# A four-layer transformer block on one core: initial loads reordered, the preparation cut into pieces of layer 0's first slot

## The chip, the core and the metric

The kernel runs on one core of a Trainium2 chip. The core has TensorE (matrix products, results in PSUM, eight banks), VectorE, ScalarE, GpSimd and SyncE (which here only issues copies), each with an instruction stream of its own, and 16 DMA engines. Streams are ordered against each other by semaphores alone. The metric is the device time of one execution in microseconds (us).

## What is computed

Four sequences `x` of 512 tokens by 128 channels go through four transformer layers. Each has self attention (16 heads of 8 channels), cross attention to 77 context tokens, and a feed-forward part, with layer norms that a condition vector modulates. Layer 0, the one that matters here, attends within windows of 64 tokens (rolled by 32) and keeps only the 16 best of 77 scores in its cross attention:

```python
qkv = jnp.roll(h @ w_qkv + b_qkv, -SHIFT, axis=1)            # windows of 64
attn = jax.nn.softmax(scores, axis=-1)
...
top_s, top_i = jax.lax.top_k(scores, TOPK)                   # cross attention of layer 0
attn = jax.nn.softmax(top_s, axis=-1)
```

The modulation is `silu(cond) @ w_ada + b_ada` (layer 1: `cond @ W + b`), 27 chunks of 128 columns over all layers, 9 of them layer 0's. Layer 1 has a self-attention mask of 512x512 and a context mask, layer 2 a context mask, layer 3 normalises its context.

## The kernel before

The host packs all weights into one array `wpack` (128 rows, 8960 columns), the modulation weights into `ada_w` (3456 columns), the biases into `cols`. In SBUF these are `W` (name weights in the trace), `ADA` (it shares the tile probs) and `COL` (columns). A batch of `x` is four tiles of 128 tokens in `xr` (part of room).

**Loads** (L332, L334). SyncE issues ten copies that all count on the semaphore `loaded`, then the four batches of `x`, then constant rows for the stacked keys. ScalarE, TensorE and VectorE each begin with a wait for all ten.

**Preparation.** TensorE makes the 27 modulation chunks and six products of biases with output weights, transposes the normalised context, and makes each layer's context keys `ck` and values `cv` (two and eight instructions per layer, since float32 operands take two). VectorE makes the masks for the context, copies modulation into the table `VEC` (vectors), splits each layer's context keys into three bfloat16 parts `kcp` and copies the values out. SyncE stacks the parts into `KC` (ctx_keys_stacked), twelve copies a layer (L351). All layers use one buffer `kc32` and one `kcp`, so VectorE waits for the twelve copies of a layer before it makes the next layer's parts. Last come layer 1's self mask (`MB`, self_bias; L1508 to L1516), its transposes on TensorE (L946) with four products for the row flags, and their way out (`MBT`, `ROPEQ`; L1520, L1522).

**Layer 0** runs in slots: slot s treats the self attention of batch s, the top-16 cross attention of batch s - 1, the end of batch s - 2, and the front (norm, query and key products, values) of batch s + 1. Slot -1 thus holds only the front of batch 0. A slot is cut into points p = 0, 1, 2, ..., and each engine's stream is written point by point, so that what stands at an earlier point is issued earlier on every engine. Within a slot:

- points 0 to 6: four blocks of window scores (32 products each) for the maxima, `minus_max` on VectorE; 8, 9: the maxima in three parts and their transposes; 10, 11: the next batch's front.
- 12, 14, 16, 18: the score blocks again, with an Exp on ScalarE each (L753). 19, 21, 23, 25: the value products in four quarters, of 64 or 32 columns. 27: the next batch's values.
- 27 to 37: division by the sums (RECIPROCAL at L1575), output product, residual, norm, and the cross attention's query.

Queries and keys are split into three bfloat16 parts and stacked by 24 copies of 64 KB on SyncE per batch (L368: `QS`, q_stacked, and `KS`, k_stacked, of which twelve each), the cross queries by 12 more (to room). The first score block of a slot waits for the 24. The names M0, M1 and `BANK_...` are PSUM banks; in slot 0 the banks 0 to 5 are free of layer 0's work, since no batch is at its cross attention yet.

**Layers 1 to 3** follow in slots of their own and start when layer 0's sequences are all done.

## Time and profile before

| what | value |
|---|---|
| median of 3 runs | 1866.88 us (1864.38 to 1871.68) |
| the profiled execution | 1873.56 us |
| its span in the trace | 1871.5 us |
| TensorE busy | 1421.5 us, 76% |
| VectorE busy | 1132.1 us, 60% |
| ScalarE busy | 928.6 us, 50% |
| GpSimd busy | 503.6 us, 27% |
| read from HBM | 9.10 MB |

The shares are means over stages that differ much. The trace is therefore read by windows and by the timeline of its first 210 us. In a row of the timeline the brackets tell how long the engine was idle before the instruction, and what ended that. Engines are PE (TensorE), PEld (its weight loads), DVE (VectorE), ACT (ScalarE), POOL (GpSimd), SP (SyncE); a q behind the name is the engine's queue of copies.

### The profile page before, as it was taken

The page shows a single profiled execution, that of the slowest core. Times are in us where ns is not written, and L with a number is a line of the kernel's source. Part 1 is how long each engine was busy: PE and PEld are TensorE (multiplying, and loading weights), DVE is VectorE, ACT ScalarE, POOL GpSimd, SP SyncE. Part 2 cuts the span into 40 slices and gives each one's busy share as a digit, 9 for nine tenths or more (in the row PEclk, how much of TensorE's full clock was granted, in tenths as well). Part 3 has the DMA queues.
Part 4 walks back from the last instruction along what each step waited for, and adds up shares of the span by engine and source line. Part 5 has one row for each costly group of instructions (what it writes and reads, how often), then busy time and mean ns, then how long its engine had stood idle before and what let it go on. Part 6 is the DMA issues. An engine that isn't in the chain of part 4 may idle for free.

```text
span 1871.5 us, 29505 instructions
## 1 busy us (share of the span) xinstructions
PE 1421.5 (76%) x10550; PEld 624.8 (33%) x10550; DVE 1132.1 (60%) x4006; ACT 928.6 (50%) x1711; POOL 503.6 (27%) x642
## 2 busy tenths in 40 slices
PE   4125567676664479999999989999999898998745
PEld 3113445453231123333333333333333333333212
DVE  2422768695662587776757676777677767662221
ACT  0002445363551025646666766666666666676422
POOL 2011333232244530523231423233232323201100
PEclk9655565657766579999999999999999999999766
DMA  5123221201000110202020202121111212101010
GB/s 194 41 34 41 29 38 23 32 3 18 1 1 22 36 37 3 57 17 43 12 46 6 53 12 49 19 40 26 34 33 27 37 23 38 22 8 28 11 19 6
DMA packets 62306, 56.93 MB, mean 30 GB/s; under 512 B 25147, under 2 KB 57883, under 8 KB 61720
## 3 DMA queue, kind: packets, MB, share of 16 engines
q1 hardware_dynamic: 49488, 40.82, 11.5%
q0 software_dynamic: 12672, 14.23, 4.2%
q8 instruction: 83, 1.36, 0.3%
q14 instruction: 63, 0.52, 0.1%
HBM read 9.10 MB, written 1.05 MB: 5 GB/s over the span
## 4 chain that ended last, share of the span: by engine, by line
PE 40%; DVE 9%; issue 8%; ACT 6%; POOL 4%; DMA 3%; SPq 1%; POOLq 0%; DVEq 0%
PE PS L913 36%; PE PS L954 4%; DMA room<-room 3%; DVE minus_max L1567 3%; ACT hidden L703 2%; POOL room L648 2%; DVE cross_minus_max L1718 1%; DVE out_normed L1547 1%; ACT probs L696 1%; DVE ctx_keys_stacked L1564 1%; ACT x_normed L684 1%; POOL x_normed L582 1%; POOL room L586 1%; ACT h_channels L684 1%; DVE stats L1535 1%
## 5 line engine op out<-in xcount | busy, mean ns | idle before, releaser
L696 ACT ACTIVATE probs<-PS 128x512 f32<-128x512 f32 x768 | 450.1, 595 | 334.1 <-PE PS L913 328.2
L1567 DVE TENSOR_REDUCE minus_max<-PS 128x1 f32<-128x512 f32 x512 | 347.1, 687 | 202.3 <-PE PS L913 200.1
L913 PE MATMUL PS<-room 128*128 128x512 bf16 (+1 forms) x776 | 286.2, 383 | 5.3 <-DVE minus_max L1567 4.0
L913 PE MATMUL PS<-probs,values 128*32 128x256 f32 (+1 forms) x4096 | 278.2, 373 | 2.6 <-ACT probs L753 2.5
L500 POOL TENSOR_TENSOR rstd<-ve,minus_half 128x4 f32<-128x4 f32 x48 | 49.2, 1026 | 815.5 <-DVE ve L1542 815.0
L1564 DVE CUSTOM_DVE_ANT_0 ctx_keys_stacked<-PS,self_bias 128x512 bf16<-128x512 f32 x256 | 172.2, 689 | 87.6 <-PE PS L913 85.1
L703 ACT ACTIVATE hidden<-PS 77x512 f32<-77x512 f32 x192 | 114.0, 594 | 79.1 <-PE PS L913 78.5
L913 PEld LDWEIGHTS PS<-probs,values 128*32 128x32 f32 (+1 forms) x4096 | 88.4, 123 | 151.1 <-issue 94.7
L913 PE MATMUL PS<-k_stacked,q_stacked 48*64 48x64 bf16 (+1 forms) x704 | 92.5, 287 | 55.2 <-DMA k_stacked<-qk_parts 24.5
L913 PE MATMUL PS<-ctx_keys_stacked,room 128*128 128x154 bf16 (+1 forms) x640 | 74.1, 240 | 66.8 <-DVE cross_minus_max L1718 31.9
L1718 DVE TENSOR_REDUCE cross_minus_max<-PS 128x4 f32<-128x308 f32 x192 | 90.8, 473 | 45.0 <-PE PS L913 41.9
L913 PE MATMUL PS<-out_channels,weights 128*128 128x512 f32 x184 | 106.8, 693 | 14.8 <-ACT probs L810 9.2
L913 PEld LDWEIGHTS PS<-room 128*128 128x128 bf16 (+1 forms) x776 | 78.1, 103 | 118.2 <-ACT probs L696 39.3
L913 PE MATMUL PS<-room,ctx_keys_stacked 128*77 128x512 bf16 x192 | 83.1, 433 | 30.1 <-ACT hidden L703 24.5
L573 POOL TENSOR_SCALAR room<-room 128x616 f32<-128x616 f32 x32 | 56.5, 1767 | 182.8 <-DVE room L1669 182.8
L913 PE MATMUL PS<-q_stacked,k_stacked 52*64 52x64 bf16 (+1 forms) x704 | 88.2, 280 | 16.7 <-ACT probs L753 8.6
L913 PE MATMUL PS<-self_bias_t,identb 128*128 128x512 bf16 x256 | 97.2, 380 | 0.0
L954 PE MATMUL PS<-ident,out_normed 128*128 128x128 f32 x288 | 53.6, 316 | 54.5 <-DVE out_normed L1547 44.6
L913 PEld LDWEIGHTS PS<-ctx_keys_stacked,room 128*128 128x128 bf16 (+1 forms) x640 | 33.1, 105 | 156.3 <-DVE cross_minus_max L1718 78.8
L913 PE MATMUL PS<-k_stacked,weights 128*128 128x512 bf16 x192 | 77.8, 405 | 9.2 <-DVE minus_max L1564 5.2
L1575 DVE RECIPROCAL recip<-PS 128x32 f32<-128x32 f32 x64 | 22.4, 351 | 98.3 <-PE PS L954 98.1
L599 POOL DMA_DIRECT2D k_stacked<-qk_parts x144 | 77.8, 548 | 3.7 <-issue 3.4
(211 smaller groups left out, 2380.8 us busy)
## 6 DMA issues: line engine op xcount, KB each, us to landing
k_stacked<-qk_parts POOLq DMA_DIRECT2D x144, 32.0 KB, 3.2
room<-qk_parts SPq DMA_DIRECT2D x144, 32.0 KB
room<-qk_parts POOLq DMA_DIRECT2D x144, 32.0 KB, 3.4
room<-room SPq DMA_DIRECT2D x72, 64.0 KB
room<-room POOLq DMA_DIRECT2D x72, 64.0 KB, 4.7
weights<-in_wpack SPq DMA_DIRECT2D x1, 4480.0 KB
q_stacked<-qk_parts SPq DMA_DIRECT2D x48, 64.0 KB
k_stacked<-qk_parts SPq DMA_DIRECT2D x48, 64.0 KB
```

Source lines behind the costliest of these rows:

```text
L500: g.tensor_tensor(rstd_[:, :], ve_[:, :], mhalf[:, :], ALU.pow).then_inc(done, 1)
L573: g.tensor_scalar(pw, pw, TAKEN / 2, None, ALU.is_le).then_inc(S["t_pick"], 1)
L599: pool.dma_start(KSs[n % 2][64 * i + 8 * r:64 * i + 8 * r + 8, 4 * half:4 * half + 4, :], qkp[64 * i + 32 * half:64 * i + 32 * half + 32, ...
L648: pool.dma_start(QX[64 + 8 * r:64 + 8 * r + 8, :, :], qxp[64:128, part, :]).then_inc(S["x_in"], 16)
L684: a_.activation(dst, src, ACT.Identity, bias=bias, scale=scale).then_inc(done, 1)
L696: a_.activation(GP[:, 4 * (grp % 2) + p % 4, :], PS[:, BANK_B[p % 2], :], ACT.Exp).then_inc(S["b_exp"], 1)
L703: a_.activation(PX[0:NC, h % 4, :], PS[0:NC, BANK_2[0], :], ACT.Exp).then_inc(S["xb_exp"], 1)
L913: return t_.matmul(o, a, m, start=start, stop=stop, **kw)
L954: ins = t_.transpose(PS[:, dst, P * t:P * t + P], src_of(t), ident[:, :])
L1564: v.tensor_tensor_reduce(biased[:, a % 2, :], PS[:, BANK_A[a % 2], :], MB[:, t, :], 1.0, TAKEN, ALU.add, ALU.max, mneg[:, t, 2 * j + i:2 * ...
L1567: v.tensor_reduce(mneg[:, t, 2 * j + i:2 * j + i + 1], PS[:, BANK_A[a % 2], :], AX.X, ALU.max, negate=True).then_inc(S["a_used"], 1)
L1718: v.tensor_reduce(mnegx[:, t, 4 * quarter:4 * quarter + 4], PS[:, BANK_1, 0:4 * NC].rearrange("p (j n) -> p j n", n=NC), AX.X, ALU.max, ne ...
```

## The change

1. **Loads.** SyncE issues five first, on a semaphore of their own (`early_in`): the columns, layer 0's nine modulation chunks, the identity, the first 384 columns of the weights and batch 0 of `x`. Then come the context, layer 0's other weights, the other 18 chunks, batches 1 to 3, and two copies of constant rows. ScalarE issues five more: the weights of layers 1 to 3, the two context masks, the self mask and the rope. These nine others count on `bulk_in`.
2. **Start.** ScalarE, TensorE and VectorE wait for `early_in` alone, make nine chunks and layer 0's vectors, and go into slot -1.
3. **Pieces.** The rest of the preparation becomes functions called at points of slot 0: at p = 0 the other chunks, the context products of layers 0 and 1, the context's norm and transposes, layer 0's key parts; at 13 the context masks and layer 1's parts; at 15, 17, 18 the vectors of layers 1, 2, 3; at 19 and 21 the context products of layers 2 and 3, with their parts one point later on VectorE; at 23 the self mask on VectorE, at 24 its transposes on TensorE, at 26 its way out.
4. **Key copies.** `kcp` gets a place for each layer (in hidden), `kc32` two buffers, so that the waits for copies between layers go. Layer 0's twelve copies stay on SyncE at the head of slot 0; the 36 of the other layers are issued by GpSimd at p = 20. The constant rows and mask rows of layers 1 to 3 are copied by SyncE at the end of slot 0. Layer 0 no longer gets constant rows.
5. **Semaphores.** Pairs for the two halves of the stacked rows become one each (`z_qk_in`, `z_x_in`). SyncE waits for the mask's end before slot 0's cross queries, ScalarE before its first Exp of the top 16 for all key copies.

```diff
             for dst, src in ((COL[:, :], cols), (ADA[:, 0:FIRST_CHUNKS * C], ada_w[:, 0:FIRST_CHUNKS * C]),
...
+                sp.dma_start(dst, src).then_inc(S["early_in"], 16)
+            sp.dma_start(xr[:, 0:T, :], x[0].rearrange("(t p) c -> p t c", p=P)).then_inc(S["early_in"], 16)
+            for dst, src in ((ctxK[:, :, :], ctx_tok), (ctxT[:, :], ctx_t),
+                             (W[:, FIRST_COLUMNS:LAYER0_COLUMNS], wpack[:, FIRST_COLUMNS:LAYER0_COLUMNS]),
+                             (ADA[:, FIRST_CHUNKS * C:len(CHUNKS) * C], ada_w[:, FIRST_CHUNKS * C:len(CHUNKS) * C])):
+                sp.dma_start(dst, src).then_inc(S["bulk_in"], 16)
+            for b in range(1, B):
...
             for s in SLOTS0:
+                if s == 0:
+                    ctx_stacks_in(0)
...
+                    else:
+                        sp.wait_ge(S["prep_kparts"], 4 * NL)
+                        sp.wait_ge(S["mask_stage"], 2 * T + 3)
...
+                if s == 0:
+                    ctx_rows_in()
...
+                    if s == 0 and p == PREP_STACK:
+
+                        for l in range(1, NL):
+                            for r, part in enumerate(KEY_PART):
+                                pool.wait_ge(S["prep_kparts"], 4 * l + (1, 3, 4)[part])
+                                for i in range(2):
+                                    pool.dma_start(KC[64 * i + 8 * r:64 * i + 8 * r + 8, l, :, :],
+                                                   kcp[64 * i:64 * i + 64, l, part, :]).then_inc(S["prep_stacked"], 16)
...
-            act.wait_ge(S["loaded"], 16 * 10)
+            for dst, src in ((W[:, LAYER0_COLUMNS:NW], wpack[:, LAYER0_COLUMNS:NW]),
+                             (mword[:, :], mask1.rearrange("(a n) -> a n", a=1).broadcast_to([P, B * NC // 4])),
+                             (mrow32[:, :], mask2.rearrange("(a n) -> a n", a=1).broadcast_to([P, B * NC])),
+                             (ms32[:, :, :], mask_self.rearrange("(t p) k -> p t k", p=P)),
+                             (ROPE[:, :, :], rope)):
+                act.dma_start(dst, src).then_inc(S["bulk_in"], 16)
+            act.wait_ge(S["early_in"], 16 * 5)
...
+            pe.wait_ge(S["early_in"], 16 * 5)
             pe.wait_ge(S["silu_ready"], 1)
+            modulation(range(FIRST_CHUNKS), M0).then_inc(S["ada_ps"], 1)
+
+            def prepared_rest():
+
+                pe.wait_ge(S["bulk_in"], 16 * 9)
+                modulation(range(FIRST_CHUNKS, len(CHUNKS)), PREP_ADA)
...
+                ctx_products(0)
+                ctx_products(1)
+                pe.wait_ge(S["ctx_norm"], 3 * B + 2)
...
+            def mask_turns():
+
+                pe.wait_ge(S["mask_stage"], 2 * T)
+                pe.wait_ge(S["kc_out"], 4)
...
+                    if s == 0 and p == 0:
+                        prepared_rest()
+                    if s == 0 and p in PREP_LATE:
+                        ctx_products(2 + PREP_LATE.index(p))
+                    if s == 0 and p == PREP_TURN:
+                        mask_turns()
...
+                    if s == 0:
+                        if p == 0:
+                            ctx_normed()
+                            out_biases()
+                            gated_biases(0)
+                            ctx_normed_out()
+                            ctx_key_parts(0)
+                            ctx_values_out(0)
+                            dve.wait_ge(S["x_loaded"], 16 * (B - 1))
+                        if p == PREP_MASK:
+                            ctx_masks()
+                            ctx_key_parts(1)
+                            ctx_values_out(1)
...
+                        if p == PREP_TURN - 1:
+                            self_mask()
+                        if p == PREP_TURN + 2:
+                            self_mask_out()
...
+FIRST_CHUNKS = 9
+FIRST_COLUMNS = 3 * C
...
+PREP_LATE = (19, 21)
+PREP_MASK = 13
+PREP_VEC = (15, 17, 18)
+PREP_TURN = 24
+PREP_STACK = 20
```

Three places show what moves. The first is ScalarE's start, before (names as in the trace; L672 is the Silu):

```order
L672 ACT_TABLE_LOAD
L672 ACTIVATE silu_cond<-columns 128x4 [waits loaded]
L675 ACTIVATE room<-PS 128x308 [waits prep_pe]
L680 ACTIVATE room<-PS,columns 128x308 [waits prep_pe]
L680 ACTIVATE room<-PS 128x308 [waits prep_kparts,prep_pe]
L680 ACTIVATE room<-PS,columns 128x308 [waits prep_kparts,prep_pe] x2
L684 ACTIVATE y_channels<-PS,vectors 128x512 [waits c1_xnT]
```

and in the changed kernel:

```order
L701 DMA weights<-in_wpack 128x6400
L701 DMA room<-in_mask 128x77
L701 DMA room<-in_mask 128x308
L701 DMA room<-in_mask_self 128x4x128
L701 DMA rope<-in_rope 128x1024
L703 ACT_TABLE_LOAD
L703 ACTIVATE silu_cond<-columns 128x4 [waits early_in]
L714 ACTIVATE y_channels<-PS,vectors 128x512 [waits c1_xnT]
```

Five loads stand ahead of the Silu now, which waits for the early five, and the context's evacuations (L675, L680) no longer stand ahead of the front's (y_channels).

The second is TensorE between the front of batch 0 (y_channels is its normed input) and its first window scores (k_stacked, q_stacked), before:

```order
L913 MATMUL PS<-y_channels,weights 128x512 [waits c1_h]
L913 MATMUL PS<-y_channels,weights 128x512
L913 MATMUL PS<-weights,y_channels 128x128 [waits z_q]
L913 MATMUL PS<-weights,y_channels 128x128 x3
L913 MATMUL PS<-k_stacked,q_stacked 64x64 [waits z_k_in,const_rows_in,z_k_in0,z_v_in,z_q_in,z_q_in0]
```

and in the changed kernel:

```order
L953 MATMUL PS<-weights,y_channels 128x128 x3
L953 MATMUL PS<-columns,probs 128x4 [waits bulk_in]
L953 MATMUL PS<-columns,probs 128x4 x8
L953 MATMUL PS<-silu_cond,probs 128x4 x9
L953 MATMUL PS<-columns,weights 128x1 x6
L953 MATMUL PS<-room,weights 128x308
L953 MATMUL PS<-weights,room 77x128 x4
L953 MATMUL PS<-room,weights 128x308
L953 MATMUL PS<-weights,room 77x128 x4
L981 MATMUL PS<-ident,room 128x77 [waits ctx_norm]
L981 MATMUL PS<-ident,room 128x77 x3
L953 MATMUL PS<-k_stacked,q_stacked 64x64 [waits z_v_in,key_rows_in,z_qk_in]
```

The other 18 chunks, the small products, the context products of layers 0 and 1 and the context's transposes have come in ahead of the scores.

The third is TensorE in slot 0 from the last score block (q_stacked) to the next batch's values (weights, y_channels) (probs with values are the value products), before:

```order
L913 MATMUL PS<-q_stacked,k_stacked 64x64 x31
L913 MATMUL PS<-probs,values 32x64 [waits z_p]
L913 MATMUL PS<-probs,values 32x64 x31
L913 MATMUL PS<-probs,values 32x64 [waits z_p]
L913 MATMUL PS<-probs,values 32x64 x31
L913 MATMUL PS<-probs,values 32x64 [waits z_u,z_p]
L913 MATMUL PS<-probs,values 32x64 x31
L913 MATMUL PS<-probs,values 32x64 [waits z_u,z_p]
L913 MATMUL PS<-probs,values 32x64 x31
L913 MATMUL PS<-weights,y_channels 128x128 [waits z_q,z_u]
```

and in the changed kernel:

```order
L953 MATMUL PS<-probs,values 32x64 [waits z_p]
L953 MATMUL PS<-probs,values 32x64 x31
L953 MATMUL PS<-room,weights 128x308 [waits vc_out,kc_out,ctx_turn]
L953 MATMUL PS<-weights,room 77x128 x4
L953 MATMUL PS<-probs,values 32x64 [waits z_p]
L953 MATMUL PS<-probs,values 32x64 x31
L953 MATMUL PS<-probs,values 32x64 [waits z_u,z_p]
L953 MATMUL PS<-probs,values 32x64 x31
L1005 MATMUL PS<-identb,self_bias 128x128 [waits kc_out,mask_stage]
L1005 MATMUL PS<-identb,self_bias 128x128 x15
L953 MATMUL PS<-room 128x128 x4
L953 MATMUL PS<-probs,values 32x64 [waits z_u,z_p]
```

The context products of layer 3 have come in behind the first quarter of the value products (those of layer 2 stand ahead of it, before these rows), and the mask's sixteen transposes and four products for the row flags (room) ahead of the last quarter.

## Rows read from the trace of the kernel before

**Rows 1.** Page, head: the span.
```profile
span 1871.5 us, 29505 instructions
```

**Rows 2.** Windows: start:end us, busy us by engine, clock, DMA share, GB/s.
```profile
27.28:50.80 23.52, 21.18 (x102) 19.61 (x102) 12.91 (x87) 1.58 (x4) 1.01 (x1) 1.00 0.13 22
50.80:92.31 41.51, 5.59 (x32) 5.02 (x32) 15.58 (x31) 1.03 (x2) 0.00 (x0) 0.59 0.17 43
...
103.09:129.21 26.12, 1.64 (x8) 1.34 (x7) 4.59 (x12) 0.75 (x3) 5.34 (x5) 0.50 0.50 60
...
150.32:165.44 15.12, 11.62 (x353) 10.51 (x344) 0.01 (x2) 5.27 (x9) 1.63 (x2) 0.50 0.35 49
```

**Rows 3.** DMA view, window and timeline of the loads; one issue held.
```profile
weights<-in_wpack SPq DMA_DIRECT2D x1, 4480.0 KB
...
probs<-in_ada_w SPq DMA_DIRECT2D x1, 1728.0 KB
...
10.00:20.00 10.00, 0.00 (x0) 0.00 (x0) 0.00 (x0) 0.00 (x0) 0.76 (x5) 1.00 0.94 385
...
5.95 11.37 SPq L334 DMA_DIRECT2D room<-in_x  x1
```

**Rows 4.** Timeline (start us, us, engine, line, operation): TensorE in the preparation.
```profile
27.63 3.97 PE L913 MATMUL PS<-silu_cond,probs 128*128 128x4 f32 x18 [27.63 <-ACT silu_cond L672]
...
39.14 2.70 PE L913 MATMUL PS<-columns,weights 128*128 128x1 f32 x12
...
42.25 1.32 PE L913 MATMUL PS<-room,weights 128*128 128x308 f32 x2
43.36 1.92 PE L913 MATMUL PS<-weights,room 128*77 128x128 f32 x8
...
102.66 2.08 PE L913 MATMUL PS<-weights,y_channels 128*128 128x128 f32 x8 [0.78 <-ACT qk L684]
```

**Rows 5.** Timeline: batch 0's front, its copies and first scores.
```profile
92.31 0.87 DVE L1535 BATCH_NORM_STATS2 stats<-room 128x6 f32<-128x128 f32 x4
...
103.09 3.97 SPq L368 DMA_DIRECT2D q_stacked<-qk_parts  x6
...
129.24 0.88 PE L913 MATMUL PS<-k_stacked,q_stacked 48*64 48x64 bf16 x32 [24.51 <-DMA k_stacked<-qk_parts]
```

**Rows 6.** Windows: the preparation's pieces that move into slot 0.
```profile
30.79:34.39 3.60, 3.60 (x18) 3.60 (x19) 3.33 (x12) 0.00 (x0) 0.00 (x0) 1.00 0.15 26
42.94:46.88 3.94, 3.94 (x22) 3.32 (x20) 3.91 (x50) 0.52 (x1) 0.00 (x0) 1.00 0.02 6
57.05:59.86 2.81, 0.00 (x0) 0.00 (x0) 2.67 (x6) 0.50 (x1) 0.00 (x0) 0.50 0.06 16
67.61:69.92 2.31, 0.00 (x0) 0.00 (x0) 2.20 (x5) 0.51 (x1) 0.00 (x0) 0.50 0.08 20
...
79.88:86.10 6.22, 0.00 (x0) 0.00 (x0) 6.12 (x12) 0.00 (x0) 0.00 (x0) 0.50 0.25 63
86.16:89.76 3.60, 3.60 (x24) 3.40 (x24) 0.00 (x0) 0.00 (x0) 0.00 (x0) 0.53 0.07 16
89.79:92.28 2.49, 0.00 (x0) 0.00 (x0) 2.48 (x4) 0.00 (x0) 0.00 (x0) 1.00 0.01 3
```

**Rows 7.** Timeline: second half of slot 0, start of slot 1.
```profile
155.81 6.74 PE L913 MATMUL PS<-probs,values 64*32 64x64 f32 x256 [1.12 <-ACT probs L753]
...
165.44 0.36 DVE L1575 RECIPROCAL recip<-PS 128x32 f32<-128x32 f32 x1 [15.11 <-PE PS L954]
...
182.67 0.88 PE L913 MATMUL PS<-k_stacked,q_stacked 48*64 48x64 bf16 x32 [0.87 <-ACT x_normed L684]
```

**Rows 8.** Window over the end of the copies for batch 1.
```profile
178.00:182.60 4.60, 2.93 (x6) 0.95 (x5) 0.04 (x1) 1.46 (x2) 0.00 (x0) 0.50 0.15 17
```

**Rows 9.** Page, parts 5 and 6: copies that GpSimd issues.
```profile
L599 POOL DMA_DIRECT2D k_stacked<-qk_parts x144 | 77.8, 548 | 3.7 <-issue 3.4
...
k_stacked<-qk_parts POOLq DMA_DIRECT2D x144, 32.0 KB, 3.2
```

More of the change, by code:

```diff
@@ L925, in _, with modulation @@
[L925 to L930 removed]
+            def modulation(chunks, bank):
+                for n in chunks:
+                    cond = COL[:, CT["cond"][0]:CT["cond"][0] + B] if CHUNKS[n][0] == 1 else scond[:, :]
+                    o = B * (n - chunks[0])
+                    ins = mm(PS[:, bank, o:o + B], ADA[:, C * n:C * n + C], cond)
+                return ins
@@ L1525, in _ @@
+            dve.wait_ge(S["early_in"], 16 * 5)
+            o, _ = CT["bq0"]
+            step(v.tensor_scalar(bqs[:, :], COL[:, o:o + 6], QSCALE, None, ALU.mult))
+            step(v.tensor_copy(identb[:, :], ident[:, :]))
+            dve.wait_ge(S["ada_ps"], 1)
+            after(modulation(range(FIRST_CHUNKS), M0))
+            vectors(0)
             dve.wait_ge(S["base_consts"], 10)
```

360 lines of the change are left out of this document (180 added, 180 removed).

## The prediction

> **What bounds the kernel now.** I read the views in this order: the windows by stage, the timeline of the first 210 us, then the lines that wait for a copy. The span is 1871.5 us [rows 1] and the profiled execution took 1873.56, so 2.1 us lie around it; the median of the runs shown, 1866.88, is 6.7 lower. I work out a difference in the trace and take it from the median.
>
> Until 27.28 nothing computes: the first matrix product starts at 27.63 [rows 4]. From 27.28 to 50.80 TensorE is busy 21.18 of 23.52 us with the modulation and the context products. From 50.80 to 92.31 nothing is: TensorE 5.59 of 41.51 us, VectorE 15.58 [rows 2]. There each layer's key parts wait until the last layer's copies have landed. Batch 0's first statistics start at 92.31, its front issues the first copy at 103.09, and the first window scores start at 129.24, after 24.51 us of waiting for the copies [rows 5]. In those 26.12 us TensorE is busy 1.64 and VectorE 4.59 [rows 2]. So two stretches stand empty: one the change removes, and one it can fill. The third is in slot 0: from 150.32 to 165.44 VectorE is busy 0.01 of 15.12 us, while TensorE is busy 11.62 [rows 2].
>
> Everything behind hangs on the slots' order. No stage behind slot 0 is bound by a time counted from the start, so I let what is saved up to slot 1's first scores (182.67, [rows 7]) reach the end whole.
>
> **The loads.** The early five carry 44 KB of columns, a third of the 1728 KB of modulation weights (576), 64 KB of identity, 384 of 8960 weight columns (192 of 4480 KB) and one batch (256 KB): 1132 KB, 1.16 MB. Beside them ScalarE's queue carries 6400 of the 8960 columns (3200 KB), the masks and the rope, 4160 KB or 4.26 MB. The engines moved 385 GB/s between 10 and 20 us [rows 3]; at that rate and with 2 us of start-up the five land at 5 us if they go first, at 8 if both queues get equal bytes, at 2 + 5.42/0.385 = 16 if all the others go ahead. Before, a load of 256 KB issued at 5.95 was held 11.37 us by what stood ahead of it [rows 3], so I lean to the late end and take 14, and 17 as the late bound. The Trainium skill (DMA: Bandwidth & Descriptors, "Queues, rings and completion order") says that an engine changes between queue rows after whole packets. With ScalarE's rows of 25.6 KB against rows of 0.4 to 4.6 KB that alone would put the early loads near 16, and the time 2 us higher than mine; no row of before shows two queues at work, so it stays apart from the sum.
>
> **The front of batch 0.** After the loads come the Silu (0.3), nine of the 27 modulation chunks (3.97 for 18 instructions, [rows 4]), then an addition and nine small vector operations. The 50 of the window 42.94 to 46.88 took 3.94 [rows 6], so these ten and their wait take about 1.4. The statistics start at 14 + 0.3 + 4.0 + 1.4 = 19.7. From there to the scores the rows are those of before, 129.24 - 92.31 = 36.9 [rows 5], so the scores start at 56.6 in place of 129.2: **72.6 us saved**. Its copies are issued 10.8 behind the statistics, at 30.5, when the other loads (27.28 before, the same bytes) are gone. If the early loads land at 8, the copies would be ready to go at 24.5 while SyncE may still be held on the x loads until about 27: the scores then start at 53 and no earlier.
>
> **What now lies under batch 0's copies.** TensorE ends the value product 10.35 + 2.08 = 12.4 behind the statistics [rows 4, 5], at 32.1, and then holds the scores back by its rest: 18 chunks 7.94, twelve small products 2.70, and twice (1.32 + 1.92 = 3.24) for the context, 17.1 together [rows 4]. That ends at 49.2, and four transposes of a normalised context (about 1) make it 50.3, against scores at 56.6: hidden, with 6 us to spare. I cost TensorE at these rows although the granted clock beside them reads 1.00 [rows 2], 2.4 GHz: the eight products at 43.36 took 1.92 and the same kind at 102.66, at 0.50 (1.2 GHz), took 2.08 [rows 2, 4], so there is no faster clock to lose. ScalarE and VectorE follow with the key parts (2.3, [rows 6]) and batch 1's statistics until about 56. That is 0 in the sum, and up to 4 if TensorE ends later than the copies. The twelve key copies of layer 0 queue on SyncE behind the 24, and only the copies of the maxima stand behind them, wanted after four more score blocks: 0.
>
> **Slot 0, what it adds.** VectorE gets masks 3.60, layer 1's parts 2.81, vectors 3.94 less the quarter that layer 0 had, 3.0, twice 2.31, the self mask 6.22 and its way out 2.49 [rows 6]: 22.7 in all, against 15.1 of idle time [rows 2]. Were they free to slide, 7.6 would stick out. They aren't: TensorE stands at the mask's transposes until VectorE has made it, with the last quarter of the value products behind it, and VectorE's next work waits for those. In times of before: VectorE is free at 150.3, and 3.60 + 2.81 + 3.0 + 4.62 + 6.22 later, at 170.6, the mask is ready. The transposes take 3.60 (174.2), the last quarter of 6.74 takes 1.7 (175.9, [rows 7]), and from there to the reciprocal it is 165.44 - 162.5 = 2.9 as before, so that starts at 178.8 in place of 165.44: **13.4 us given back**. Where the stall at the mask goes, the two late context products (3.24 each, [rows 4]) are hidden in it; without it they would cost 6.5, which is less. Ends: 7.6, and 13.4 + 6.5 = 20 if both delay VectorE in turn. The row of VectorE's idle time carries the chain, so 13.4 is what I take.
>
> **GpSimd and the copies of the other layers.** They were 48 on SyncE; now 36 leave GpSimd from slot 0's middle at 0.548 each [rows 9], about 20 us, from some 154 to 175 in times of before. The next thing on GpSimd is a deviation wanted around 176 + 13: 0. On the DMA engines they meet batch 1's 24 copies, which ended before 182 (the share falls to 0.15 in the window 178.00 to 182.60, [rows 8]), and those are wanted by slot 1's scores at 182.67 + 13.4 = 196: 14 us of slack. The 48 used a share of at most 0.17 over 41.51 us [rows 2], 7.1 us of all engines; 36 of them are 5.3, which at the 0.50 that the 24 copies reach is 11 us. Under 14, so 0, with up to 6 over it as a bound should they drain slower. The mask rows that SyncE now copies behind slot 0's query copies have no one close behind them.
>
> **The sum.** 72.6 - 13.4 = 59.2. The profiled time becomes 1873.6 - 59.2 = 1814.4, and the median 1866.9 - 59.2 = **1807.7**.
>
> **Rivals.**
> *The early loads aren't early* (so the change doesn't do what it says): ScalarE's own five issues are held as SyncE's was for 11.37 us, or the small rows only get through with all the rest. The Silu stands behind them, so all starts near 27: statistics at 32.7, scores at 69.6, saved 59.6 - 13.4 = 46, time 1821. For it: the row that was held. Against it: that queue took nine issues before one was held, and here it is five. 0.12.
> *Slot 0 costs more*: the transposes' stall and the late products add up (20), and the copies of batch 1 come 6 late: saved 72.6 - 26 = 47, time 1820. For it: three engines wait for each other in turn there. 0.15.
> *Slot 0 costs less, or the loads come first*: scores at 53 (76.2) and only 7.6 given back: 68.6, time 1798. For it: the early five are issued within 3 us. Against it: 4.26 MB beside them. 0.13.
> *Slower than before*: GpSimd's copies go one after another instead of overlapping. At 3.2 us from issue to landing [rows 9] 36 of them are 115 us; if batch 1's copies had to wait for those too, slot 1 would start at 154 + 115 = 269 in place of 196, 73 more, and 59 saved turn into 14 lost: 1881. It decides once a copy takes over 2.8 us ((196 + 59 - 154)/36). Against it: 144 of them were issued in 77.8 us. 0.02.
> The forecast itself has the rest, 0.58.
>
> **Range and chances.** The forecast's own bounds are scores at 53 to 59.6 and 7.6 to 20 given back, 1798 to 1817; with the two late rivals (1820, 1821) it is 1796 to 1823. A measurement of this kernel can tell about 0.5%, 9 us, from no change. All cases but the last two per cent end over 0.5% faster; for what none of them names I leave 0.02 within it and 0.01 more slower: faster 0.95, same 0.02, slower 0.03.
>
> **What would show it.** Right: the first matrix product near 14, the first statistics near 20, the scores near 57 behind a wait for copies and not for TensorE's own work; in slot 0 a wait of TensorE for VectorE at the mask's transposes, and slot 1's scores near 182.7 - 59 = 124; from there the same distances to the end. Wrong: a first product near 27, scores that wait for the modulation's rest, slot 1's scores that wait for copies, or an end that is nearer to before than slot 1 is.

## The result: 1816 us for 1869, and the profile after

Beside runs of the kernel before on the same chip the changed kernel took 1815.95 us (four runs, 1812.5 to 1818.9) against 1869.28 (four runs, 1864.4 to 1872.7): ratio 0.972, 95% interval 0.9705 to 0.9736. Twice more, each time on one chip with the kernel before, it gave 0.9696 (0.9674 to 0.9718) and 0.9713 (0.9697 to 0.9728). It is faster, by 53 to 57 us. The forecast was 1807.7, in a range of 1796 to 1823: the sign and the place were right, the time is 8 us over the forecast and inside the range. The profiled execution took 1812.47 us where 1814.4 was forecast.

The timeline of the changed kernel (start us, us, engine, line, operation, in brackets the idle time before it and what ended it) has the same landmarks as [rows 5] and [rows 7], with the new one in front and the mask's transposes in slot 0:

```profile
19.51 0.20 ACT L703 ACTIVATE silu_cond<-columns 128x4 f32<-128x4 f32 x1 [14.74 <-DMA room<-in_x]
24.75 0.87 DVE L1612 BATCH_NORM_STATS2 stats<-room 128x6 f32<-128x128 f32 x4
...
61.60 0.88 PE L953 MATMUL PS<-k_stacked,q_stacked 48*64 48x64 bf16 x32 [8.58 <-DMA k_stacked<-qk_parts]
...
103.73 1.89 PE L1005 MATMUL PS<-identb,self_bias 128*128 128x128 bf16 x16 [9.17 <-DVE room L1582]
...
109.90 0.36 DVE L1652 RECIPROCAL recip<-PS 128x32 f32<-128x32 f32 x1
...
125.24 0.88 PE L953 MATMUL PS<-k_stacked,q_stacked 48*64 48x64 bf16 x32 [0.87 <-ACT x_normed L714]
```

| us | before | after | less |
|---|---|---|---|
| batch 0's first statistics | 92.31 | 24.75 | 67.6 |
| first window scores | 129.24 | 61.60 | 67.6 |
| reciprocal in slot 0 | 165.44 | 109.90 | 55.5 |
| slot 1's first scores | 182.67 | 125.24 | 57.4 |
| copies of the max rows, slots 1, 2, 3 | 204.71, 294.56, 383.25 | 147.53, 237.95, 326.92 | 57.2, 56.6, 56.3 |
| last copies of layer 0's stream | 600.96 | 543.78 | 57.2 |
| span | 1871.5 | 1810.7 | 60.8 |

So 67.6 us are saved in front of the first scores, 10.2 are given back by slot 1's scores, and from there the distance holds until layer 1. The span's 60.8 is some 3 more than that; two other profiled executions of the same changed kernel had spans of 1817.6 and 1809.4, so I read nothing into it.

The windows by stage, in the columns of [rows 2]: from batch 0's first copy to the scores, then from the first added VectorE piece to the reciprocal, and on to slot 1's scores.

```profile
35.58:61.59 26.01, 17.44 (x80) 16.41 (x79) 10.64 (x40) 1.90 (x6) 6.36 (x6) 0.89 0.54 68
...
82.58:109.88 27.30, 15.89 (x400) 13.77 (x390) 22.66 (x80) 5.95 (x11) 23.43 (x38) 0.68 0.56 76
109.90:125.20 15.30, 6.28 (x20) 2.77 (x20) 4.87 (x19) 3.06 (x5) 1.88 (x4) 0.74 0.37 64
```

The first was 26.12 us long before and is as long now, but TensorE does 17.44 us of work in it for 1.64, VectorE 10.64 for 4.59: the preparation has gone under the copies. In the second VectorE is busy 22.66 us where [rows 2] had 0.01 of 15.12. These are the two sides of the trade: the hole under the copies was filled at no cost here, the hole in slot 0 was smaller than what was put into it.

### The profile page after: what moved, and what is told of

The parts are those of the page before. It is cut to its first block, busy times and chain, and to the rows that moved or that the text cites. A ratio compares the mean times of both kernels' runs of the same rounds, so it can differ in the third digit from the quotient of the medians.

```text
span 1810.7 us, 29502 instructions
## 1 busy us (share of the span) xinstructions
PE 1412.2 (78%) x10550; PEld 620.0 (34%) x10550; DVE 1134.3 (63%) x4007; ACT 927.8 (51%) x1711; POOL 533.4 (29%) x678
## 3 DMA queue, kind: packets, MB, share of 16 engines
q10 hardware_dynamic: 1104, 4.26, 0.7%
## 4 chain that ended last, share of the span: by engine, by line
PE 41%; DVE 10%; issue 8%; ACT 6%; POOL 5%; DMA 3%; SPq 1%; POOLq 0%; DVEq 0%
PE PS L953 37%; PE PS L1013 4%; DMA room<-room 3%; DVE minus_max L1644 3%; ACT hidden L733 2%; POOL room L673 2%; DVE cross_minus_max L1820 1%; DVE out_normed L1624 1%; ACT probs L726 1%; DVE ctx_keys_stacked L1641 1%; ACT x_normed L714 1%; POOL x_normed L607 1%; POOL room L611 1%; ACT h_channels L714 1%; DVE stats L1612 1%
## 5 line engine op out<-in xcount | busy, mean ns | idle before, releaser
L953 PE MATMUL PS<-k_stacked,q_stacked 48*64 48x64 bf16 (+1 forms) x704 | 92.5, 287 | 38.8 <-issue 14.8
L598 POOL TENSOR_SCALAR room<-room 128x616 f32<-128x616 f32 x32 | 56.6, 1769 | 178.3 <-DVE room L1771 178.3
L1013 PE MATMUL PS<-ident,out_normed 128*128 128x128 f32 x288 | 53.3, 315 | 52.9 <-DVE out_normed L1624 43.0
L624 POOL DMA_DIRECT2D room<-qk_parts x144 | 77.9, 550 | 0.0
```

The costliest lines, as they stand in the source:

```text
L598: g.tensor_scalar(pw, pw, TAKEN / 2, None, ALU.is_le).then_inc(S["t_pick"], 1)
L624: pool.dma_start(KSs[n % 2][64 * i + 8 * r:64 * i + 8 * r + 8, 4 * half:4 * half + 4, :], qkp[64 * i + 32 * half:64 * i + 32 * half + 32, ...
L953: return t_.matmul(o, a, m, start=start, stop=stop, **kw)
L1013: ins = t_.transpose(PS[:, dst, P * t:P * t + P], src_of(t), ident[:, :])
```

## Experiments

All are made from the changed kernel. A time is set against the changed kernel's where both ran on the same chip, and else by the ratio to the kernel before.

**The changed kernel itself, twice.** It was run as a base for the others.

> The changed kernel again, as the yardstick for the kernels that run beside it. It should repeat 1812 to 1819 us, first waits of ScalarE until about 19.5 us, first window scores at 61.6, slot 1's first scores at 125.2.

Measured 1812.93 us, first scores at 61.19, reciprocal 109.67, slot 1's scores 125.01.

> The changed kernel again, beside the variants with one more load: first scores of batch 0 at 61 to 62, the copies at 67 GB/s, 1811 to 1816.

Measured 1811.94 us, first scores at 60.66, slot 1's scores 124.20; the same landmarks within about 1 us each time.

**ScalarE's loads behind the early ones.** The early loads came at 19.5, 5.5 us behind the forecast. What held them can be read from the queues. The view of the DMA queues (packets, MB, share of 16 engines) for the window 4 to 8 us of the changed kernel has, with q10 ScalarE's queue and q1 SyncE's,

```profile
q10 hardware_dynamic: 64, 1.64, 94.9%
q1 hardware_dynamic: 64, 0.02, 2.1%
```

and for 12 to 16 us

```profile
q10 hardware_dynamic: 601, 0.39, 63.3%
q1 hardware_dynamic: 598, 0.47, 37.3%
```

Both queues get the same number of packets, 64 and 64, 601 and 598; with rows of 25.6 KB on the one side and 0.3 KB on the other that is 1.64 MB against 0.02. The Trainium skill (DMA: Bandwidth & Descriptors, "Queues, rings and completion order") states that rule, whole packets in turn, and the trace agrees. The edit lets ScalarE issue only once the early loads are there:

```diff
-            for dst, src in ((W[:, LAYER0_COLUMNS:NW], wpack[:, LAYER0_COLUMNS:NW]),
-            ...
-                act.dma_start(dst, src).then_inc(S["bulk_in"], 16)
             act.wait_ge(S["early_in"], 16 * 5)
             a_.activation(scond[:, :], ...).then_inc(S["silu_ready"], 1)
+            for dst, src in ((W[:, LAYER0_COLUMNS:NW], wpack[:, LAYER0_COLUMNS:NW]),
+            ...
+                act.dma_start(dst, src).then_inc(S["bulk_in"], 16)
```

> ScalarE issues its five loads after the early five have landed and after the Silu, not before. Theory (the two queues take turns piece by piece, so ScalarE's rows of 25.6 KB hold up SyncE's small ones): the early five land at 6 to 9 us and not at 19.5, the first window scores stand at 49 to 52 and not at 61.6, and the time is 9 to 12 us under the changed kernel's. Rival A (the early five are slow by themselves, being small rows): they land at 14 or later and the time is less than 4 us lower. Rival B (the early start only moves the wait to the other loads, for which TensorE's rest waits): early five at 6 to 9, but TensorE waits for the others until 28 or later and the scores come at 57 or later, less than 5 us lower.

Measured 1797.8 us (ratio 0.962, 0.9596 to 0.9644), 15.1 less than the changed kernel. Its timeline:

```profile
7.65 0.21 ACT L697 ACTIVATE silu_cond<-columns 128x4 f32<-128x4 f32 x1 [5.63 <-DMA room<-in_x]
...
42.66 0.59 PE L953 MATMUL PS<-k_stacked,q_stacked 48*64 48x64 bf16 x32
48.51 0.88 PE L953 MATMUL PS<-k_stacked,q_stacked 48*64 48x64 bf16 x32 [5.26 <-DVE minus_max L1727]
```

The early loads land by 7.65, as expected: their late landing was ScalarE's rows beside them. Both rivals fall; TensorE's rest waited for the other loads for 1.48 us only, until 26.85. The scores were a surprise. They start at 42.66, right behind TensorE's rest and without any wait for a copy, 6 to 9 us earlier than I expected. Against the changed kernel's 61.19 that is 18.5 us, of which the loads explain 12; 3.9 us are lost again by slot 1's first scores (110.35 for 125.01), above all at the second block, which waits 5.26 us for VectorE's context pieces. So the 15 us at the end hold two things, the earlier loads and quicker copies, and this run does not separate them. The copies had drained at a different rate, as the windows show (last two columns: share of the DMA engines, GB/s):

```profile
28.00:32.00 4.00, 4.00 (x21) 4.00 (x20) 0.45 (x1) 0.00 (x0) 1.44 (x2) 1.00 0.45 111
32.00:36.00 4.00, 4.00 (x20) 4.00 (x21) 0.00 (x0) 0.00 (x0) 0.00 (x0) 1.00 0.54 106
```

In the changed kernel the same copies move like this:

```profile
42.00:46.00 4.00, 4.00 (x20) 4.00 (x21) 0.00 (x0) 0.00 (x0) 0.00 (x0) 1.00 0.61 71
46.00:50.00 4.00, 4.00 (x17) 3.56 (x18) 2.49 (x14) 0.00 (x0) 0.00 (x0) 1.00 0.57 63
```

I come back to it below.

**The mask's transposes later.** In slot 0 TensorE stands 9.17 us at the mask's transposes, with the last quarter of the value products behind them. The edit puts them, and what VectorE takes from them, where TensorE has its slack, at the norm behind the products.

```diff
-                    if s == 0 and p == PREP_TURN:
+                    if s == 0 and p == Z_NORM[0]:
                         mask_turns()
...
-                        if p == PREP_TURN + 2:
+                        if p == Z_NORM[3]:
```

> Only the place of the mask's transposes on TensorE moves (from ahead of the last quarter of the value products to behind the residual's transposes), and its way out on VectorE with it. Nothing is removed. Theory (TensorE stands at the transposes until VectorE has made the mask, and the last value products stand behind them): slot 0's first reciprocal comes about 6 us earlier (103 to 104 and not 109.9), and the time is 5 to 8 us under the changed kernel's. Rival (VectorE's 22.7 us of pieces against 15 us of idle time are what delays, wherever TensorE waits): less than 2 us lower.

Measured 1805.64 us (ratio 0.9659, 0.9637 to 0.9682), 7.3 less. The interval just touches the changed kernel's (from 0.9674), but all four times (up to 1808.3) lie below all four of its (from 1811.6). The reciprocal comes at 103.03 for 109.67 and slot 1's first scores at 118.34. TensorE's timeline:

```profile
98.68 1.50 PE L953 MATMUL PS<-probs,values 64*32 64x64 f32 x46 [4.49 <-issue]
...
109.60 1.91 PE L1005 MATMUL PS<-identb,self_bias 128*128 128x128 bf16 x16
111.31 1.95 PE L953 MATMUL PS<-room 128*128 128x128 f32 x8
...
118.34 0.88 PE L953 MATMUL PS<-k_stacked,q_stacked 48*64 48x64 bf16 x32 [0.88 <-DMA k_stacked<-qk_parts]
```

The value products no longer stand behind the self mask, and some 7 us of the 12 that slot 0 had added up to the reciprocal are gone. TensorE still stands 4.49 us in the middle of the last quarter; the profile names nothing that ends that, and I can't say what it is. At slot 1's scores the wait is now for a copy: the slack behind GpSimd's copies has been used up.

**The masks under batch 0's copies.** VectorE was busy 10.64 of 26.01 us there. The edit makes both masks before slot 0 and turns the self mask behind TensorE's rest.

```diff
                             ctx_normed()
+                            ctx_masks()
+                            self_mask()
                             out_biases()
...
                         prepared_rest()
+                        mask_turns()
```

(and takes them from their points in slot 0, with the waits that go with that).

> The context masks and the self mask go to VectorE at the head of slot 0, where it waits for the modulation's rest, and the mask's transposes to TensorE right before the first window scores, where it waits for copies. Theory (both stretches are empty, and slot 0's surplus is the mask): the first window scores stay within 2 us of 61.6, slot 0 from its first scores to slot 1's takes 54 to 57 us and not 63.6, and the time is 7 to 10 us under the changed kernel's. Rival (the head of slot 0 is full, so that what goes in comes out later): scores at 64 to 68, time less than 4 us lower.

Measured 1799.29 us (ratio 0.9625, 0.9593 to 0.9656), 13.6 less, beyond the 7 to 10 expected. The first scores come at 59.01, 2.2 earlier, the reciprocal at 97.07, 12.6 earlier; slot 1's scores at 116.89, only 8.1 earlier. TensorE's timeline:

```profile
116.89 0.88 PE L953 MATMUL PS<-k_stacked,q_stacked 48*64 48x64 bf16 x32 [3.94 <-DMA k_stacked<-qk_parts]
119.10 0.88 PE L953 MATMUL PS<-k_stacked,q_stacked 48*64 48x64 bf16 x32 [1.32 <-DVE minus_max L1727]
```

SyncE needed 8.04 us to issue the last six key copies of batch 1, which took 5.34 in the changed kernel and 3.87 with nothing beside them, while GpSimd issued its 36 from 82.37 to 102.63. So with 10 us taken out of slot 0 the two sets of copies do collide, and slot 1 waits for them.

It still gains more than expected, for slot 1 takes the wait back: its max rows copies come at 132.27, 15 earlier than 147.09. While the scores wait for the copies VectorE does its other work, and the second block follows 2.2 us behind the first, where in the changed kernel it waits for VectorE:

```profile
130.06 0.89 PE L953 MATMUL PS<-k_stacked,q_stacked 48*64 48x64 bf16 x32 [3.94 <-DVE minus_max L1727]
```

The same work of VectorE lets the twelve cross query copies go ahead of the scores: they are issued at 114.26, 11.2 earlier than in the changed kernel (125.44). And they drain faster. TensorE's first product that waits for them comes at 124.79 for 139.60, 14.8 earlier, so 3.6 us are the rate. Two windows while they drain, this variant's and the changed kernel's:

```profile
116.00:120.00 4.00, 1.76 (x64) 1.49 (x64) 3.57 (x15) 0.00 (x0) 1.01 (x1) 0.50 0.42 103
```

```profile
130.00:134.00 4.00, 1.59 (x64) 1.32 (x61) 3.02 (x6) 0.00 (x0) 0.00 (x0) 0.50 0.57 65
```

Here they were issued while batch 1's copies were still landing, there on engines with nothing to do. The three parts, 8.1, 3.1 for going ahead of the scores and 3.6 for the rate, make the 14.8.

This variant also shows batch 0's copies change their rate under way, with no other load beside them:

```profile
44.00:48.00 4.00, 4.00 (x17) 3.56 (x17) 3.90 (x6) 0.00 (x0) 0.00 (x0) 1.00 0.57 64
48.00:52.00 4.00, 4.00 (x18) 3.51 (x17) 3.86 (x21) 0.00 (x0) 0.00 (x0) 1.00 0.56 88
```

**GpSimd's copies back on SyncE.** The forecast took them at 0. The edit gives the 36 to SyncE again, behind slot 0's query copies.

```diff
-                    if s == 0 and p == PREP_STACK:
-                        for l in range(1, NL):
-                            ...
-                                    pool.dma_start(KC[64 * i + 8 * r:...], kcp[...]).then_inc(S["prep_stacked"], 16)
...
                 if s == 0:
+                    for l in range(1, NL):
+                        ctx_stacks_in(l)
                     ctx_rows_in()
```

> One part undone: the 36 key copies of the later layers' contexts are issued by SP again, behind slot 0's query copies, and not by GpSimd; all else as changed. Theory (GpSimd's queue takes them off SP's path at no cost): SP has 36 x 0.65 = 23 us more to issue, after its last query copy of slot 0, before the copies of slot 1's max rows, which stood at 147.5 in the changed kernel; with SP's part done near 125 there, the max rows copies come at about 150 to 170 and the program is 3 to 20 us longer, 1816 to 1833. Rival (SP has the room, and GpSimd's copies only load the DMA engines beside batch 1's copies): no change or up to 4 us faster, batch 1's 24 copies landing earlier.

Measured 1827.34 us (ratio 0.9787, 0.977 to 0.9804): against the changed kernel's three ratios (0.9696 to 0.972) 12 to 17 us more, some 14. Slot 1's first scores are unmoved, at 125.14; behind them the timelines of SyncE and ScalarE have

```profile
134.36 24.07 SPq L350 DMA_DIRECT2D ctx_keys_stacked<-hidden  x36
...
160.36 2.10 ACT L817 ACTIVATE hidden<-room,topk_minus_max 128x77 f32<-128x77 f32 x8 [17.46 <-DMA ctx_keys_stacked<-hidden]
```

ScalarE's exponentials, which overwrite the tile the copies read from, wait 17.46 us for them. In the changed kernel they start at 143.72, after 1.24 us of waiting for VectorE. SyncE's own order is late as well, as expected: the max rows copies come at 165.35 for some 147. Which of the two sets the end is not separated. Either way GpSimd's queue is where some 14 of the 57 us are kept, and the rival, that SyncE had the room, falls.

**Both early pieces together.** ScalarE's loads late, the masks early, the two late context products one point later.

```diff
-PREP_LATE = (19, 21)
+PREP_LATE = (20, 22)
```

> Three edits at once on the changed kernel: ScalarE issues its five loads after the Silu, VectorE's mask pieces stand at the start of slot 0 under the wait for the copies with the self mask's TensorE pieces behind TensorE's rest, and the late layers' key products stand one point later. Apart the first two gave 15.1 and 13.6 us. Theory (their gains are at two places, but the second one needs the wait for the copies that the first one shortens by 6 us; GpSimd's 36 copies meet batch 1's 24): together 18 to 25 us, 1788 to 1795, with slot 1's first scores 12 to 16 us after the reciprocal of slot 0 and released by a copy. Rival (fully additive): 28 us, 1785.

Measured 1790.94 us (ratio 0.9595, 0.9579 to 0.9611): by the ratios some 22 us less than the changed kernel (19 to 23 by its three ratios) and 76 less than before, the fastest kernel of this study. It is in the range of "not fully additive" (18 to 25), though not by the release that I named for it. The late context products' move has no run of its own, so its share is not known. TensorE's timeline:

```profile
45.92 0.59 PE L953 MATMUL PS<-k_stacked,q_stacked 48*64 48x64 bf16 x32
51.16 0.80 PE L953 MATMUL PS<-k_stacked,q_stacked 48*64 48x64 bf16 x32 [4.64 <-DVE minus_max L1727]
...
105.15 0.88 PE L953 MATMUL PS<-k_stacked,q_stacked 48*64 48x64 bf16 x32 [0.87 <-ACT x_normed L714]
```

The first scores come 3.3 us later than with the loads alone (42.66), since with quick copies TensorE's own work, now with the mask's transposes in it, is what ends last there. Slot 1's scores wait for no copy.

**Why the copies drained at 110 GB/s instead of 67.** In the variants with ScalarE's loads late they had begun while the bulk of the loads still filled the engines. So I put a load that nobody needs beside them: nine chunks of modulation weights, 576 KB, into the place where they already stand, issued by ScalarE behind the values.

```diff
                                 out_of(dst[0:..., s2:...], src..., S["z_v_in"])
+                            if n == 0:
+                                act.wait_ge(S["ada_ps"], 1)
+                                act.dma_start(ADA[:, 0:FIRST_CHUNKS * C],
+                                              ada_w[:, 0:FIRST_CHUNKS * C]).then_inc(S["early_in"], 16)
```

(and one wait of ScalarE for it, ahead of the first context keys; the small load and the load ahead, further down, have it too)

> The changed kernel, and beside batch 0's 24 copies ScalarE issues one more load, the same 9 chunks of modulation weights into the same place again, right after the values are out (near 38); nothing reads it. The copies alone moved 67 GB/s at 0.58 of the engines' time here, but 99 to 111 GB/s where they began beside the bulk of the loads (the variant with ScalarE's loads late). Theory (a second queue at work at their start takes them out of the slow pattern): first scores of batch 0 at 53 to 57 instead of 61.2, and 4 to 8 us less in all, 1805 to 1809. Rival (the pattern goes by something else, or the load just takes its share): first scores at 61 to 63, 1813 to 1815.

Measured 1807.64 us (ratio 0.9694, 0.9662 to 0.9726). Its windows:

```profile
36.00:38.00 2.00, 2.00 (x14) 2.00 (x13) 1.97 (x5) 0.08 (x1) 1.94 (x2) 0.64 0.86 178
...
42.00:46.00 4.00, 4.00 (x17) 3.56 (x18) 1.69 (x12) 0.00 (x0) 0.00 (x0) 0.50 0.57 120
46.00:50.00 4.00, 4.00 (x19) 3.56 (x18) 0.81 (x4) 0.00 (x0) 0.00 (x0) 0.50 0.45 121
```

and its timeline of TensorE:

```profile
53.61 0.88 PE L958 MATMUL PS<-k_stacked,q_stacked 48*64 48x64 bf16 x32 [3.22 <-DMA k_stacked<-qk_parts]
```

After the load is gone the copies go on at 120 GB/s, and the scores start at 53.6 for 61.6. Moving more bytes made the transfer shorter. It was repeated beside the changed kernel:

> The kernel with the 576 KB load beside the copies again, for an interval against the changed kernel on the same chip. Theory: 6 to 8 us less than the changed kernel (first scores at 53.6 for 61.2), so 1805 to 1809. Rival (what is won at the scores is given back later, by GpSimd's copies that meet batch 1's): within 3 us of it.

Measured 1806.98 us against 1811.94 on the same chip (ratios to before 0.9688, 0.9667 to 0.971, and 0.9713, 0.9697 to 0.9728). The medians are 5.0 apart, 1 under the range of the theory, and the two intervals just overlap, so I take the gain at the end as likely, not as shown. The trace is plainer: first scores at 53.85 and 60.66, slot 1's at 117.92 and 124.20, layer 1's first max rows copies at 598.29 and 605.63.

*Is it the two queues?* The twelve key copies of batch 0 issued by ScalarE, the twelve query copies by SyncE.

```diff
-                        stack_parts(KS, qkp[:, 1, :, :], KEY_PART, S["z_kpart"], n, ..., i)
+                        if n:
+                            stack_parts(KS, qkp[:, 1, :, :], KEY_PART, S["z_kpart"], n, ..., i)
```

(and the same twelve issues in ScalarE's program, behind the values).

> The changed kernel, with batch 0's 12 key copies issued by ScalarE, behind the values, and the 12 query copies by SP: two queues carry the same packets at once. Theory (one queue leaves a part of the engines idle, two together fill them): above 90 GB/s and a share over 0.7 near 40 to 46, first scores at 53 to 56, right behind TensorE's rest, and 5 to 8 us less, 1805 to 1808. Rival (the rate is that of the writes into 8 partitions each, whichever queue): 67 GB/s and 0.58 again, first scores at 60 to 62, 1812 to 1814.

Measured 1813.17 us (ratio 0.9711, 0.9697 to 0.9726): no difference from the changed kernel. First scores at 60.22, and the windows' row

```profile
42.00:46.00 4.00, 4.00 (x21) 4.00 (x20) 0.00 (x0) 0.00 (x0) 0.00 (x0) 1.00 0.59 67
```

The theory falls: the same packets in two queues drain as slowly as in one.

*How much must stand beside them, and when?* One chunk (64 KB) instead of nine at the same place, and the nine chunks six us earlier.

```diff
-                                act.dma_start(ADA[:, 0:FIRST_CHUNKS * C], ada_w[:, 0:FIRST_CHUNKS * C])
+                                act.dma_start(ADA[:, 0:C], ada_w[:, 0:C])
```

> As the load beside the copies, but one chunk of 64 KB instead of nine. Theory A (any packets of another queue between them take the copies out of their slow pattern): above 95 GB/s from 40 on, first scores at 53 to 56. Theory B (it takes packets for as long as the copies need to pile up, 1 to 2 us of full engines): 64 KB is 0.2 us of the engines' time and changes nothing, 67 GB/s, first scores at 61.

One execution: 1816.99 us, first scores at 60.05 behind 9.67 us of waiting, and this row of the windows:

```profile
42.00:46.00 4.00, 4.00 (x17) 3.56 (x18) 1.65 (x12) 0.00 (x0) 0.00 (x0) 0.50 0.59 69
```

Theory A falls, and theory B fits. The two loads have the same number of packets on ScalarE's queue between 35 and 42 us, 144, with 0.59 and 0.07 MB; so it is not the number that counts. The load six us earlier is issued behind ScalarE's first output:

```diff
                             out_of(HF[:, :], PS[:, BANK_Z[0], :], S["c1_h"], vec(0, n, 0, 1), vec(0, n, 0, 0))
+                            if n == 0:
+                                act.wait_ge(S["ada_ps"], 1)
+                                act.dma_start(ADA[:, 0:FIRST_CHUNKS * C], ...).then_inc(S["early_in"], 16)
```

> The 576 KB load issued some 5 us earlier, behind ScalarE's first output of batch 0 (near 29.8), so that it has landed (near 33) before the first copy is issued at 35. Theory (what counts is that the copies begin while the engines are full, not that the load was there): 67 GB/s and first scores at 61 again. Rival (a load before them wakes or warms something that lasts): above 95 GB/s, first scores at 53 to 56.

One execution: 1814.97 us, first scores at 60.81. Its windows show the load, and then the copies:

```profile
30.00:32.00 2.00, 2.00 (x3) 0.96 (x4) 0.00 (x0) 0.00 (x0) 0.00 (x0) 1.00 0.92 253
...
42.00:46.00 4.00, 4.00 (x20) 4.00 (x21) 0.00 (x0) 0.00 (x0) 0.00 (x0) 1.00 0.59 68
```

A load that has landed before them does nothing. What is shown, for batch 0's 24 copies in windows of 4 us, with no other load there and until they run out: begun on idle engines they move 63 to 78 GB/s at a share of 0.55 to 0.61, on one queue or two, in all but one execution; begun beside a big load they keep 97 to 131 GB/s at a share of 0.44 to 0.58 long after it (two kernels with ScalarE's loads late, two executions of the load beside). The small load and the early one were executed once each. TensorE's granted clock, which differs between some of these windows (0.50 and 1.00), isn't the cause: it reads 0.50 with the 576 KB load and with the 64 KB one, and only the first is fast. The cross query copies of the variant with the early masks (103 GB/s from 116 to 120) show the upper rate in another place, behind GpSimd's copies, whose packets are small; so what fills the engines at the start need not be a load of large rows. Why a backlog at the start lasts is open, and so is what raised the rate half way in that variant.

## Why the prediction came out right, and where its terms were off

**What bounds the kernel: right.** The stretches named as empty were the ones that closed. The first product on TensorE starts at 19.86 for 27.63 before, batch 0's front runs at once behind it, and what was between 27 and 92 is gone.

**The loads: mis-sized, 14 forecast, 19.5 measured, over its own late bound of 17.** The late end was the right end: by 19.5 ScalarE's queue had moved all of its 4.26 MB, since both queues get packets one for one and rows of 25.6 KB went in turn with rows of 0.3 KB. That alone is the 16 of my sum with all the others ahead. Two things are over it. SyncE's queue had moved 1.72 MB by then, 0.56 of them loads that stand behind the early five: at 385 GB/s 1.5 us, by my estimate. And I let everything move at the 385 GB/s of [rows 3]; the same window of the changed kernel reads

```profile
10.00:20.00 10.00, 0.14 (x1) 0.17 (x2) 0.30 (x2) 0.20 (x1) 0.77 (x5) 1.00 1.01 286
```

with the engines as full (1.01) but 286 GB/s: between 12 and 16 us 601 + 598 packets, small ones on both queues, carried only 0.86 MB. All in all 5.98 MB had moved by 19.5, with 2 us of start-up at 342 GB/s; that is the other 1.9 us. My estimate by the Trainium skill's rule (DMA: Bandwidth & Descriptors, "Queues, rings and completion order"), 16, was nearer than my own term, and would still have been short by these two things. I had set it apart because no row of before showed two queues at work; the row to use was the size of a queue's rows, which the reference and the diff give. It was the larger of the two misses. With ScalarE's loads late the early five landed 12 us sooner and the end came 15 sooner, though the latter holds the quicker copies too. Of the rival "the early loads aren't early" the part with the small rows happened, and by nearly half; its other part did not: ScalarE's five issues were done by 3.45. (Before, ten issues and not nine went through before one was held.)

**The front of batch 0: right.** From the Silu to the statistics 5.2 us (5.7 forecast), from there to the scores 36.85 (36.9). Saved: 67.6, for 72.6.

**Hidden under the copies: right, by row.** TensorE's rest, in the changed kernel's timeline:

```profile
37.01 3.84 PE L953 MATMUL PS<-columns,probs 128*128 128x4 f32 x18
40.71 3.98 PE L953 MATMUL PS<-silu_cond,probs 128*128 128x4 f32 x18
44.55 2.70 PE L953 MATMUL PS<-columns,weights 128*128 128x1 f32 x12
...
52.59 0.43 PE L981 MATMUL PS<-ident,room 77*128 77x77 f32 x4
```

It runs from 37.01, 12.3 behind the statistics (12.4 forecast), to 53.0, so 16.0 us where the forecast, with its transposes, had 18.2, and 8.6 us of waiting for copies remain behind it for 6. That so much of it fits only because the copies are slow, I did not see: in the variants with ScalarE's loads late and copies at 99 to 122 GB/s the rest is what the scores wait for, and with the load beside the copies 3.2 us of waiting are left.

**Slot 0's give-back: the mechanism right, the size 10.2 for 13.4.** Set the times of before 67.6 earlier, and the steps of the forecast read: mask ready at 103.0, transposes done at 106.6, last quarter done at 108.3, reciprocal at 111.2. Measured: 103.7, 107.2, 108.3, 109.9. The wait is where it was put, and so is its owner ([9.17 <-DVE room L1582] in the first rows above). What was off comes behind it, in TensorE's timeline:

```profile
91.63 1.04 PE L953 MATMUL PS<-weights,room 128*77 128x128 f32 x8
...
107.24 1.10 PE L953 MATMUL PS<-probs,values 64*32 64x64 f32 x64
108.27 1.16 PE L953 MATMUL PS<-weights,y_channels 128*128 128x128 f32 x8
```

The eight output products took 1.16 where they took 2.07 before, the quarter of the value products 1.10 where I took 1.7 from [rows 7]. From the quarter's end to the reciprocal it was 1.6 for 2.9, and from there to slot 1's scores 15.3 for 17.2. The window 109.90 to 125.20 has a granted clock of 0.74; the stretches of slot 0 in [rows 2] had 0.50. TensorE had been busy with the context products and the value products, and with the mask, before it rose. Being busy isn't all there is to it: before, TensorE ran without a gap from 155.81 to 166.41, and the windows of these 11 us read 0.50. Nor does it come each time: of the nine profiled executions whose slot 0 has this order of work, eight have the output products at 1.16, and the ninth, with the small load, at 2.07; there it is 66.0 us from slot 0's first scores to slot 1's, for 63.6. What raises the clock is open.

I had written that there was no faster clock to lose; I did not ask whether there was one to win. The first half was misread too, for the trace of before has, 2 us behind the eight products at 1.92 from which I took it,

```profile
45.63 1.04 PE L913 MATMUL PS<-weights,room 128*77 128x128 f32 x8
```

**GpSimd's copies: 0 forecast and 0 found, and near its edge.** GpSimd's timeline has the issues, and a window shows the engines where batch 1's copies end:

```profile
88.16 22.15 POOL L550 DMA_DIRECT2D ctx_keys_stacked<-hidden  x36 [3.79 <-DVE hidden L1532]
```

```profile
118.00:122.00 4.00, 1.11 (x4) 0.71 (x4) 1.12 (x4) 0.53 (x1) 1.47 (x3) 0.50 0.21 32
```

36 issues in 22.15 us, 20 forecast. The share of the engines is down to 0.21 at 118 to 122, and 0.00 from 120 on, with scores at 125.24: some 5 us of slack left, where the forecast left 3 (14 less 11). When slot 0 was made 6.5 and 10.4 us shorter (from its scores to the reciprocal), slot 1's scores waited 0.88 and 3.94 us for copies. The slower-than-before rival (copies one after another) did not happen, and the opposite edit, SyncE again, cost some 14 us.

**The sum.** 67.6 - 10.2 = 57.4 for 59.2: two misses of 5.0 and 3.2 that stand against each other, and that they do is luck: the loads' term was wrong for a reason that has nothing to do with the clock in slot 0. Measured between the medians it is 53 to 57. Of the 8 us between forecast and result, 1.8 are the sum; the kernel before was 2.4 slower in this comparison than in the runs shown; the remaining 4 are in how the medians of a few runs fall (53.3, 56.9 and 55.3 us between kernels in three comparisons).

## What to carry to other kernels

Sending a load first does not make it early when another engine's queue sends large rows beside it: where a first load decides the start, hold the other queue back until it has landed (here the first loads came 12 us sooner and the end 15, some of it by quicker copies). When work is moved into a hole, ask after the order and not only the sum: what waits behind the last piece to be ready set slot 0's price, and moving that piece, not making it cheaper, gave 7 us back. A transfer that hides other work should be measured before the work is called free; the same copies drained at 63 to 131 GB/s here.

## What the hardware showed that I had not expected

The copies into eight partitions each have two rates here, 63 to 78 and 97 to 131 GB/s, and mostly keep the one that they started in (batch 0's in the variant with the early masks went from 64 to 88 half way, and I don't know why). A 576 KB load beside their start was enough for the upper one; 64 KB in as many packets was not, nor 576 KB that had landed 2 us before.

The granted clock that a window reads isn't the pace of TensorE at the start of the program. Eight products of 128x128 took 1.91 us at 48.28 in a window that reads 1.00,

```profile
48.28 1.91 PE L953 MATMUL PS<-weights,room 128*77 128x128 f32 x8
```

and 1.04 at 91.63 in one that reads 1.00 too (2.4 GHz). From 38 to 42 us TensorE ran 21 products in the changed kernel at a reading of 1.00 (first row), and 21 in the variant with the load beside the copies at a reading of 0.50, 1.2 GHz (second row).

```profile
38.00:42.00 4.00, 4.00 (x21) 4.00 (x20) 2.28 (x10) 0.00 (x0) 3.15 (x4) 1.00 0.55 74
```

```profile
38.00:42.00 4.00, 4.00 (x21) 4.00 (x20) 1.36 (x8) 0.00 (x0) 2.30 (x3) 0.50 0.60 167
```
A stretch's clock is better taken from the duration of an instruction that occurs at both.
